# Weight splitting in the first pass of an attention and feed-forward kernel: another plan of slots, and x of pass 1 through ScalarE's queue

### What is the reference?

```python
def _conv(x, w, b, mask):                      # w is normalised by rows (_ws)
    return (jnp.einsum('oc,bct->bot', _ws(w), x) + b[None, :, None]) * mask
# attention over channels: x (16, 256, 1024), y = ctx (16, 256, 512), 8 heads of 32
q, k, v = split(_conv(y, wq, bq, mc)), split(_conv(y, wk, bk, mc)), split(_conv(x, wv, bv, m))
scores = softmax(einsum('bhdt,bhet->bhde', q, k) / SCALE)
out = _conv(einsum('bhde,bhet->bhdt', scores, v).reshape(...), wo, bo, m) + x
out = normalised over channels * gamma + beta, * mask
# feed-forward
route_probs = softmax(xr @ wr.T); routes_k, indices_k = top_k(route_probs, 2)
gates = routes_k / sum(routes_k)
h = silu(silu(xr @ w1.T) @ w3.T) @ w2.T        # w1, w3, w2: 1024 x 1024
out = zeros_like(xr)                           # xr: 4096 tokens of 1024
for k in range(2):
    out = out.at[indices_k[:, k]].add(gates[:, k:k + 1] * h)   # indices are 0..7: eight rows
# whole
x = x + tanh(g_xattn) * attention(layernorm(x), ctx, ...)
x = x + tanh(g_ffn) * ffn(layernorm(x), ...)
```

### What does the change do?

Each block's slot and group are planned anew: block 5 is split ahead of the groups, the others behind the ffn work of groups 0 to 5 instead of ahead of it. In group 8 TensorE waits for w3's blocks one by one, at the step that reads each, instead of for all at the first step. The load of x of pass 1 leaves SyncE's queue, where it stood ahead of w3's turns, and is issued by ScalarE in group 0 of pass 0.

```diff
     def w_slot(i):
-        return ((3, 0), (4, 0), (0, 0), (1, 0), (2, 0), (0, 1), (1, 1), (2, 1),
-                (0, 2), (1, 2), (2, 2), (0, 3), (1, 3), (2, 3), (0, 4), (0, 5))[i]
+        return ((3, 0), (4, 0), (0, 0), (1, 0), (2, 0), (4, 1), (0, 1), (1, 1),
+                (2, 1), (0, 2), (1, 2), (0, 3), (2, 2), (0, 4), (2, 3), (0, 5))[i]
     def w_blocks(g):
-        return {0: (5, 6, 7), 1: (8, 9), 2: (10, 11), 3: (12, 13), 4: (14,), 6: (15,)}.get(g, ())
+        return {0: (6,), 1: (7, 8), 2: (9, 10), 3: (11, 12), 4: (13, 14), 5: (15,)}.get(g, ())
...
             def pair(j, last=False):                              # SyncE
-                load_x(j)
                 if j == 1:
                     for i in range(FT, 2 * FT):
                         turn(i)
+                else:
+                    load_x(j)
...
-                    if g == FT and d == 0 and first_pair(j):      # TensorE
-                        for slot, n in enumerate((6, 4, 4)):
-                            pe.wait_ge(w_turned[slot], 32 * n)
+                    if g == FT and first_pair(j):
+                        slot, used = w_slot(FT + d)
+                        pe.wait_ge(w_turned[slot], 32 * (used + 1))
...
                 if w3:                                            # ScalarE, group()
-                    for i in w_blocks(g):
-                        w_high(i)
                     if g in (0, 2, 4, 6, FT):
                         n = (0, 2, 4, 6, FT).index(g)
-                        act.wait_ge(w_turned[(3, 4, 1, 2, 0)[n]], (32, 32, 128, 128, 192)[n])
+                        act.wait_ge(w_turned[(3, 4, 1, 2, 0)[n]], (32, 64, 96, 128, 192)[n])
                     if g == FT:
                         act.wait_ge(sm["fs_set"], 2)
                 ffn(j, g)
+                if w3:
+                    if g == 0:
+                        load_next_x()
+                    for i in w_blocks(g):
+                        w_high(i)
...
+            def load_next_x():
+                for b in range(2):
+                    act.wait_ge(out_done[b], 16)
+                    act.wait_ge(sm["xs2_ready"], CH * (1 + b))
+                    act.dma_start(xa[b], xd[2 + b]).then_inc(x_in[b], 16)
...
             y_high(1, 0)                                          # ScalarE, ahead of pass 0
             y_high(1, 1)
+            w_high(5)
...
+                ffn(j, g)                                         # VectorE, group()
                 if w3:
                     for i in w_blocks(g):
                         w_low(i)
-                ffn(j, g)
...
                 y_low(1, b)                                       # VectorE, ahead of pass 0
+            w_low(5)
```

### What did one profiled run look like?

How to read it: one execution, slowest core, us unless ns; L and a number is a source line. 1 busy time by engine, 2 the same in 40 slices (tenths; PEclk the granted TensorE clock), 3 DMA queues, 4 the chain that set the end, 5 groups by cost and what they waited for, 6 DMA issues and landing times.

```text
span 1135.8 us, 17656 instructions
## 1 busy us (share of the span) xinstructions
PE 1043.5 (92%) x6502; PEld 594.8 (52%) x6502; DVE 805.0 (71%) x1915; ACT 469.9 (41%) x714; POOL 415.6 (37%) x498
## 2 busy tenths in 40 slices
PE   4672898999999999999999999999999999999998
PEld 2461454645555455645555455645555455644452
DVE  5987688975798668975798668975798668963221
ACT  4378344263335424263335424263336424262341
POOL 2493015831267014831267014831167015820000
PEclk9786889999999999999999999999999999999999
DMA  8705983153002700153002600162002600063000
GB/s 306 193 20 107 217 205 46 38 147 114 1 20 87 191 0 0 37 149 109 0 18 92 185 0 0 37 157 101 0 18 97 181 0 0 0 166 132 1 1 2
DMA packets 129377, 90.20 MB, mean 79 GB/s; under 512 B 103135, under 2 KB 112933, under 8 KB 129341
## 3 DMA queue, kind: packets, MB, share of 16 engines
q1 hardware_dynamic: 127280, 88.16, 28.1%
q10 hardware_dynamic: 2060, 1.58, 0.5%
HBM read 47.75 MB, written 16.81 MB: 57 GB/s over the span
## 4 chain that ended last, share of the span: by engine, by line
PE 55%; DVE 21%; POOL 9%; ACT 6%; issue 6%; DMA 2%; SPq 1%; POOLq 0%; ACTq 0%; DVEq 0%
PE bank L665 39%; PE bank L539 6%; DVE ub L1227 5%; POOL xbuf L415 3%; POOL mtmp L412 3%; POOL coc L376 2%; DVE ub L1247 2%; PE bank L548 2%; DVE bst L1176 2%; DVE ub L1243 2%; ACT ub L864 2%; PE bank L612 1%; ACT h_hi L905 1%; DVE x_hi L1187 1%; DVE act_t L1344 1%
## 5 line engine op out<-in xcount | busy, mean ns | idle before, releaser
L665 PE MATMUL bank<-xt_hi,w1b 128*128 128x512 f16 x1024 | 326.4, 381 | 1.8 <-DMA xt_lo<-mrow 1.2
L665 PE MATMUL bank<-w3b,h_hi 128*128 128x512 f16 x1024 | 304.5, 379 | 0.0
L665 PE MATMUL bank<-xt_lo,w1b 128*128 128x512 f16 x512 | 194.9, 381 | 0.0
L665 PE MATMUL bank<-w3b,h_lo 128*128 128x512 f16 x512 | 194.0, 379 | 0.0
L899 ACT ACTIVATE act_t<-bank,fs 128x512 f32<-128x512 f32 x128 | 86.9, 679 | 191.3 <-PE bank L665 191.3
L1349 DVE SCALAR_TENSOR_TENSOR h_lo<-act_t,h_hi 128x512 f16<-128x512 f32 x128 | 98.8, 772 | 91.7 <-ACT h_hi L905 91.7
L665 PEld LDWEIGHTS bank<-xt_hi,w1b 128*128 128x128 f16 x1024 | 100.5, 98 | 116.9 <-issue 3.7
L905 ACT ACTIVATE h_hi<-act_t 128x512 f16<-128x512 f32 x128 | 80.8, 631 | 193.8 <-DVE act_t L1344 193.8
L1344 DVE SCALAR_TENSOR_TENSOR act_t<-act_t,bank 128x512 f32<-128x512 f32 x128 | 86.6, 676 | 100.6 <-ACT act_t L899 100.3
L665 PEld LDWEIGHTS bank<-w3b,h_hi 128*128 128x128 f16 x1024 | 98.0, 98 | 76.0
L432 POOL TENSOR_TENSOR ub<-bo_b,mcur 128x512 f32<-128x512 f32 x64 | 65.4, 1051 | 189.7 <-DVE dg L1202 176.9
(11 more groups left out here) (197 smaller groups left out, 1792.8 us busy)
## 6 DMA issues: line engine op xcount, KB each, us to landing
xbuf<-in_x_dram SPq DMA_DIRECT2D x16, 1024.0 KB, 8.7
out_dram<-xbuf SPq DMA_DIRECT2D x16, 1024.0 KB, 4.4
x_lo<-in_ctx_dram SPq DMA_DIRECT2D x16, 512.0 KB, 3.4
mrow<-in_mask_dram SPq DMA_DIRECT2D x16, 512.0 KB, 4.5
w1b<-in_w_dram SPq DMA_DIRECT2D x8, 512.0 KB, 6.7
w3b<-in_w_dram SPq DMA_DIRECT2D x8, 512.0 KB, 7.8
xbuf<-in_w_dram SPq DMA_DIRECT2D x1, 4096.0 KB, 13.7
xt_hi<-x_hi SPq DMA_TRANSPOSE x32, 3.4
```

Of the source, the lines that this page charges most:

```text
L665: mm = pe.matmul(bk[:, :], left, right, start=d == 0 and n == 0, stop=d == FT - 1 and n == 2)
```

### What were the times without the change?

| | |
|---|---|
| median of 3 runs | 1135.68 us (1135.35 to 1136.47) |
| the profiled execution | 1137.7 us, span 1135.8 us |
| TensorE matmuls | 1043.5 us busy, 92% of the span |
| VectorE | 805.0 us, 71% |
| ScalarE | 469.9 us, 41% |
| GpSimd | 415.6 us, 37% |
| mean granted clock of TensorE | 0.974 |

### What happened to the run time?

About level: a run takes 0.17% less time than it did.

| | before | changed |
|---|---|---|
| median, 20 runs each | 1136.38 us (1135.02 to 1137.44) | 1133.93 us (1132.38 to 1137.38) |
| ratio | | 0.9983, 95% interval 0.9976 to 0.9989 |
| profiled execution, its span | 1137.7, 1135.8 us | 1137.38, 1135.6 us |

The change is faster by 0.17% by the ratio; the medians differ by 2.45 us (0.22%). Both profiled executions are long ones, 1.3 us above the median before and 3.45 us above it after, where it is the longest of the 20: the two traces differ by 0.3 us, and show where time goes, but some waits longer than in the median run. (Lines of the changed kernel are numbered one to twelve higher: L548 is L549, L1156 is L1168.)

What follows compares the result with a forecast made beforehand. In pass 0 TensorE was taken to be held by weight pieces ahead of its inputs' work on ScalarE and VectorE. From 1135.7 us, minus 11.1 of waits and clock, plus 3 given back: 1127.6 us, range 1122.5 to 1133.0.

Steps and rivals of the forecast that it cites:

- what bounds the early groups: Pass 0: three pieces ahead of group 0's tanh on ScalarE delay it to 133.40 us, so TensorE stands still.
- the sum's first term: Pass 0, TensorE: 6.0 us of waits for scaled q and z_used plus lower-clock time can go, 11.1 us together.
- The clock's share: TensorE's lower clock after its waits, 134 to 150 and 158 to 171 us: 3.4 and 1.7 us can go.
- the two pieces of group 2: On ScalarE, said to wait 3.90 us for a transpose sharing the DMA engines with x of pass 1.
- what is given back: Groups 4 and 5: pieces 13 to 15 load an already busy VectorE, so TensorE waits an estimated 3 us longer.
- The rival it named: x collides with w1's last transposes, the 3.90 us wait returns ahead of pieces 7 to 10: 1138 us; slower 0.05.

### Why was the prediction wrong?

The direction was right, and the size was not: 8.1 us were forecast and 2.45 came (1136.38 to 1133.93 us, ratio 0.9983, 0.9976 to 0.9989; the range ended at 1133.0 us).

**The main cause.** The weight pieces (each the work on one block: its high half on ScalarE, its low half on VectorE) were moved behind each group's ffn work, but not taken away. Between group 1's ffn and the split of x of pass 1 into halves, VectorE and ScalarE, not TensorE, set the pace of pass 0, and the pieces lie in their chain. In the profiled executions VectorE reached group 1 at 135.43 instead of 143.68 us, had nine pieces (12.56 us) left where it had five (6.27 us), and reached the split at 189.33 instead of 188.08 us; the first product of group 8 with x, for which TensorE waits on that split, began at 195.81 instead of 195.55 us, and the rest of the span, 940 us, was the same.

That stretch of VectorE's work grew from 44.4 to 53.9 us. In that execution, of 1137.38 us against a median of 1133.93, 3.92 us of it were one wait for a late transpose; where that wait was not, with x back in SyncE's queue or its load cut to 64 columns, the stretch took 49.9 and 49.3 us. So, as an estimate, some 5 of the 8.25 us gained at group 1 are given back to the pieces in any case, and the 3 that are left are near the 2.45 us of the medians.

The runs that show the bound: with VectorE's share of pieces 6 to 15 cut to 64 of 1024 columns the changed kernel took 1129.58 us, 4.35 less, and with ScalarE's share cut as well 1124.93 us, 9.0 less, while every transpose and the load of x were still done. The pieces were not cut in the kernel before, so how far they set its pace too is not shown.

**Right: what bounds the early groups.** The prediction said that the pieces ahead of group 0's tanh hold TensorE. They did: the tanh went from 133.40 to 123.33 us, TensorE's waits of 3.3 and 0.6 us went, and its granted clock in 134 to 150 us rose from 0.79 to 1.00.

**Wrong: the sum's first term.** It booked 5.4 + 0.6 us of waits and 5.1 us of clock as 11.1 us that can go. A wait of TensorE for scaled q says only that VectorE and ScalarE are late there; what it is worth is what they gain, not the length of the wait. The clock's share was large too: it was taken over the whole stretches, with TensorE's 6.0 us of standing in them; over the busy time alone, 12.07 and 10.94 us, the same clocks give 4.0 us and not 5.1, as an estimate. (And of the two pieces of group 2 that it has waiting 3.90 us, only one waits so; nothing in the sum hangs on that.) In the profiled executions TensorE's waits between 115.1 and 246 us add up to 12.4 us before (5.4 + 1.6 + 1.6 + 1.3 + 1.0 + 0.9 + 0.6) and 12.9 after (5.7 + 2.2 + 1.7 + 1.2 + 1.1 + 1.0), at a mean clock of 0.94 in both. So most of what was to go was moved, not removed; by the medians 2.45 us went.

**Wrong: what is given back.** The prediction allowed 3 us, for two and a half pieces in groups 4 and 5; by the medians 11.1 - 2.45 = 8.65 us did not come. Two things were not counted: four more pieces fall behind group 1's ffn, and ScalarE's halves of them count too. Cutting the low halves of pieces 13 to 15 alone gave 1.1 us (1132.84 us), and in its trace ScalarE's pieces 13 and 14 still kept `cb`, which TensorE waits for, back by 2.2 us; with ScalarE's shares of pieces 6 to 15 cut too, that wait was 0.6 us.

**The rival it named, the collision of x with w1's last transposes, is real, but not the main cause.** It said that x would hold up w1's last transposes, that a wait for them would return ahead of the early pieces, and gave 1138 us. In the profiled execution of 1137.38 us that came about: piece 8 waited 4.05 us for block 4, and the stop before the second scores grew from 2.0 to 5.7 us. It did not come each time: with the load of x in the same place and only low halves cut, of pieces 13 to 15 or of 6 to 15, the transposes were as slow (9.1 and 8.9 us for the two of block 5), but piece 8 waited 0.80 and 0.89 us. With x back in SyncE's queue the kernel took 1133.33 us, and with the load cut to 64 columns 1133.06 us, against 1133.93 us: 0.6 and 0.9 us of medians, which the intervals do not tell from nothing. Moving x alone, in the kernel before, gave a ratio of 0.9998 (0.9988 to 1.0007). That the collision causes the changed kernel's wide spread (5.0 us between its shortest and longest run of 20, 1.3 of 6 with the load cut) is possible and not shown: with the load as in the change, and pieces cut, the spread was 5.1, 1.1 and 1.5 us, of 8, 5 and 4 runs.

**Without visible effect: the waits for w3's blocks one by one.** In neither trace does TensorE wait for a block of w3; in the changed kernel the last transpose was issued at 187.55 us and group 8 began at 195.81 us. That part was not tried alone.

### What carries over to other kernels?

When the busiest engine waits on a second one, ask how much work the second has left before the next point where the first must wait for it; moving that work behind the present wait may only move the wait, as most of it was moved here. A cheap test is to cut the suspected work to a sliver and keep every wait: 9.0 us of medians here for all pieces against 0.9 us for the suspected load. Set the time of a profiled execution beside the median (1137.38 against 1133.93 us here, more than the whole gain) before a wait in it is called the cause. Find also the last point where the traces still differ (here the first long product, behind which every trace had 939.3 to 940.3 us left): here what did not move that point earned nothing.

### What did the runs show of the hardware?

A VectorE operation slowed beside a GpSimd one, and both paid. VectorE's two pieces 13 and 14 took 3.76 us, where two such pieces took 2.48 us elsewhere in the same run, while GpSimd built its bias tiles; with x back in SyncE's queue the two took 3.76 us again. GpSimd in the changed kernel:

```profile
174.07 5.99 POOL L433 TENSOR_TENSOR ub<-bo_b,mcur 128x512 f32<-128x512 f32 x4
```

And with VectorE's low halves of pieces 6 to 15 cut to 64 columns:

```profile
168.03 4.03 POOL L433 TENSOR_TENSOR ub<-bo_b,mcur 128x512 f32<-128x512 f32 x4
```

The Trainium skill, page "SBUF — State Buffer", section "Who interferes with whom", says that a VectorE instruction with two inputs in SBUF contends with a GpSimd instruction that reads SBUF. A piece reads two (the weight and its high half), and the trace agrees: 1.28 us more on VectorE and 1.96 us more on GpSimd. So these two pieces, planned into that stretch, cost VectorE half as much again.

The second is the price of a plain load beside DMA transposes: two transposes of one block took 10.4 us of SyncE's queue while 2 MB of x came in through ScalarE's, and 2.7 us where x was cut to 64 columns.
